# Layer 0 head attention: block products on TensorE after block transposes on VectorE, in place of GpSimd products and VectorE sums

## What was changed

q and k of a tile are spread by 32x32 block transposes on VectorE (windows of 32 columns at a step of 9) so that features lie on partitions; k and q of a token pair are then multiplied on TensorE as products of 9 rows, 32 columns of weights (one token's 16 heads beside 16 zeros) and 16 moving columns, 128 of them a tile, in four 32x32 blocks of the array. GpSimd pads v with masks (two instructions a tile), VectorE transposes it, multiplies the probabilities by the inverse sums and transposes them, and TensorE does 64 products a tile for the values, whose output ScalarE copies in the layout that the projection takes. The trip through DRAM is gone. Block 0's first transpose to features permutes the tokens of a tile to suit, through a product with a rearranged identity. A stage now has four `chain` steps in fixed places, in all 11 stages, so that 45 lie there and 12 behind.

```diff
 CH_START, CH_QKV, CH_MOD, CH_GATES = 3, 1, 3, 1
-CH_SUM, CH_EXPM, CH_TAIL, CH_L1 = 2, 2, 0, 0
...
+CH_HEADS, CH_L1 = 4, 0
+QZW = 2 * HEADS
+QZ = (TOK + 1) * QZW
+VPW = (DH + 1) * QZW
...
+        qz = kexp_flat[:, 0:2 * QZ].rearrange("p (i n) -> p i n", i=2)
+        kd = kexp_flat[:, 2 * QZ:2 * QZ + 2 * HEADS * TOK].rearrange("p (i n) -> p i n", i=2)
+        VB0 = 2 * QZ + 2 * HEADS * TOK
+        vb = kexp_flat[:, VB0:VB0 + 3 * HEADS * TOK].rearrange("p (i n) -> p i n", i=3)
+        VP0 = VB0 + 3 * HEADS * TOK
+        vpad = kexp_flat[:, VP0:VP0 + 2 * VPW].rearrange("p (i n) -> p i n", i=2)
+        OT0 = VP0 + 2 * VPW
+        oT0 = kexp_flat[:, OT0:OT0 + 4 * P].rearrange("p (i c n) -> p i c n", i=2, c=2)
+        def windows(buf, count, step):
+            return bass.AP(buf.tensor, buf.offset, [list(buf.ap[0]), [step, count], [1, TOK]])
...
-                        mm = pe.transpose(ps[0:C, 2 * h + c, (t % HT) * P:(t % HT + 1) * P],
-                                          xn[:, t, c * C:(c + 1) * C], ident[:, :])
+                        dst = ps[0:C, 2 * h + c, (t % HT) * P:(t % HT + 1) * P]
+                        if i == 0:
+                            mm = pe.matmul(dst, xn[:, t, c * C:(c + 1) * C],
+                                           ident[:].rearrange("p (j q s) -> p q j s", q=B, s=4), start=True, stop=True)
+                        else:
+                            mm = pe.transpose(dst, xn[:, t, c * C:(c + 1) * C], ident[:, :])
...
-                def sum_products(t):
-                    pe.wait_ge(qk_prod, t + 1)
+                def head_scores(t):
+                    pe.wait_ge(qk_heads, t + 1)
                     if t < 2:
                         pe.wait_ge(v_sb, 2)
                     else:
                         pe.wait_ge(sub_done, t - 1)
-                    for d in range(DH):
-                        mm = pe.matmul(ps[:, t % 2, 0:HEADS * HEADS], ident[:, :],
-                                       prod_slot[t % 2][:, d * HEADS * HEADS:(d + 1) * HEADS * HEADS],
-                                       start=d == 0, stop=d == DH - 1)
-                        chain(share(CH_SUM, d, DH))
+                    kt = kd[:, t % 2].rearrange("p (t h) -> p t h", h=HEADS)
+                    for m in range(HEADS):
+                        for tau in range(2):
+                            tok = m // 2 * 4 + tau * 2 + m % 2
+                            col = tok * QZW + HEADS * (1 - tau)
+                            for c in range(B):
+                                row = slice(TOK * c, TOK * c + DH)
+                                mm = pe.matmul(ps[TOK * c:TOK * c + TOK, t % 2, m * HEADS:(m + 1) * HEADS],
+                                               qz[row, t % 2, col:col + QZW], kt[row, tok, :],
+                                               start=tau == 0, stop=tau == 1)
+                        if m == HEADS // 2 - 1:
+                            chain(1)
                     mm.then_inc(s_ps, 1)
...
+                def head_values(t):
+                    pe.wait_ge(heads_norm, t + 1)
+                    pe.wait_ge(v_heads, t + 1)
+                    if t:
+                        pe.wait_ge(gated1, t)
+                    else:
+                        pe.wait_ge(gate_sb, T)
+                    vt = vb[:, t % 3].rearrange("p (j s n) -> p j s n", s=2, n=TOK)
+                    for j in range(8):
+                        for tau in range(2):
+                            for c in range(B):
+                                row = slice(TOK * c, TOK * c + TOK)
+                                mm = pe.matmul(ps[row, 2, (tau * 8 + j) * HEADS:(tau * 8 + j + 1) * HEADS],
+                                               vt[row, j, tau, :],
+                                               probsT[row, t % 2, j * TOK + tau * HEADS:j * TOK + (tau + 1) * HEADS],
+                                               start=True, stop=True)
+                    mm.then_inc(o_ps, 1)
+                def head_project(t):
+                    pe.wait_ge(oT_sb, t + 1)
+                    if t == 0:
+                        pe.wait_ge(ld_w[n], 16 * 3)
+                    for c in range(2):
+                        mm = pe.matmul(ps[:, 2, 0:D], oT0[:, t % 2, c, :], wp[:, 0, c, :], start=c == 0, stop=c == 1)
+                    mm.then_inc(pr_ps, 1)
...
                 for st in range(0 if n else ATT0):
                     if 0 <= st - 3 < T:
-                        o_transpose(st - 3)
-                    if st < T:
-                        sum_products(st)
-                    if 0 <= st - 3 < T:
-                        project(st - 3)
+                        head_project(st - 3)
                     if st == 0:
                         for i in range(T):
                             spread_gates(i)
                             chain(share(CH_GATES, i, T))
-                    elif st < EXPM:
-                        for i, e in enumerate(EXPM_AT[st]):
-                            expm(e, share(CH_EXPM, i, len(EXPM_AT[st])))
+                    chain(1)
+                    if st < T:
+                        head_scores(st)
                     else:
-                        chain(CH_TAIL)
+                        chain(1)
+                    chain(1)
+                    if 0 < st < EXPM:
+                        for e in EXPM_AT[st]:
+                            expm(e, 0)
+                    chain(1)
+                    if 0 <= st - 2 < T:
+                        head_values(st - 2)
                     if st == ATT0 - 2:
                         ln_transpose(2 * n + 1, 0)
...
-                def sum_probs(t):
+                def split_qk(t):
+                    v.wait_ge(qkv_sb, t + 1)
+                    if t == 0:
+                        v.wait_ge(pads_zero, 1)
+                    if t >= 2:
+                        v.wait_ge(s_ps, t - 1)
+                    v.transpose(qz[:, t % 2, HEADS:HEADS + TOK * QZW].rearrange("p (t w) -> p w t", w=QZW)[:, 0:HEADS, :],
+                                windows(qkv[:, t, 0:D], HEADS, DH))
+                    v.transpose(kd[:, t % 2].rearrange("p (t h) -> p h t", h=HEADS),
+                                windows(qkv[:, t, D:2 * D], HEADS, DH)).then_inc(qk_heads, 1)
+                def split_v(t):
+                    v.wait_ge(v_padded, t + 1)
+                    if t >= 3:
+                        v.wait_ge(o_ps, t - 2)
+                    count = DH + 1 if t < 3 else DH
+                    v.transpose(vb[:, t % 3].rearrange("p (t d) -> p d t", d=HEADS)[:, 0:count, :],
+                                vpad[:, t % 2, 0:count * QZW].rearrange("p (d w) -> p d w", w=QZW)).then_inc(v_heads, 1)
+                def normalise_probs(t):
                     v.wait_ge(exp_done, t + 1)
-                    link(v.tensor_reduce(rowmax[:, t % 2, :], by_head(probs[:, t % 2, :]), AX.X, ALU.add))
+                    p = by_head(probs[:, t % 2, :])
+                    link(v.tensor_reduce(rowmax[:, t % 2, :], p, AX.X, ALU.add))
                     link(v.reciprocal(rinv[:, t % 2, :], rowmax[:, t % 2, :]))
-                def weigh_heads(t):
-                    prod = prod_pv[t % 2].rearrange("p (h d k) -> p h d k", h=HEADS, d=DH)
+                    link(v.tensor_tensor(p, p, rinv[:, t % 2, :].unsqueeze(2).to_broadcast([P, HEADS, HEADS]), ALU.mult))
                     if t >= 2:
-                        v.wait_ge(o_stored, 16 * B * (t - 1))
-                    v.wait_ge(pv_prod, t + 1)
-                    dst = o_heads[:, t % 2].rearrange("p (h d) -> p h d", h=HEADS)
-                    for i in range(2):
-                        hs = slice(HC * i, HC * i + HC)
-                        link(v.tensor_reduce(dst[:, hs], prod[:, hs], AX.X, ALU.add))
-                        chain(share(CH_EXPM, i, 2))
-                    v.tensor_tensor(dst, dst, rinv[:, t % 2, :].unsqueeze(2).to_broadcast([P, HEADS, DH]),
-                                    ALU.mult).then_inc(heads_out, 1)
+                        v.wait_ge(o_ps, t - 1)
+                    v.transpose(probsT[:, t % 2, 0:HEADS * HEADS],
+                                probs[:, t % 2, 0:HEADS * HEADS]).then_inc(heads_norm, 1)
...
@@ -1019,21 +1079,20 @@
                 for st in range(0 if n else ATT0):
-                    if 1 <= st <= T:
-                        sum_probs(st - 1)
-                    if st < T:
-                        chain(CH_SUM)
-                        shift_scores(st)
                     if 0 <= st - 3 < T:
                         gate1(st - 3)
-                    if 1 <= st <= T:
-                        weigh_heads(st - 1)
-                    elif st == 0:
+                    if st == 0:
                         chain(CH_GATES)
-                    elif st < EXPM:
-                        chain(CH_EXPM)
+                    chain(1)
+                    if st < T:
+                        split_qk(st)
+                        chain(1)
```

(155 more changed lines are left out.)

1 line of the change is left out of this document (removed).

## What the kernel has to compute

```python
q, k, v = (qkv[:, :, 0], qkv[:, :, 1], qkv[:, :, 2])      # each n, t, h, d = 32, 32, 16, 9
attn = jnp.einsum('nthd,ntkd->nthk', q * scale, k)        # 16 x 16 for each token
attn = jax.nn.softmax(attn, axis=-1)
out = jnp.einsum('nthk,ntkd->nthd', attn, v)
out = out.transpose(0, 2, 1, 3).reshape(n, t, d)
return out @ proj_w + proj_b
...
U, _ = jnp.linalg.qr(P)                                   # 144 x 64, for the rotation
R = expm(A)                                               # A: 16 skew matrices, 64 x 64
```

## Baseline

| what | value |
|---|---|
| time, median of 3 | 548.41 us |
| the profiled execution, time / span | 549.85 us / 547.7 us |
| granted TensorE clock, mean | 0.81 |
| busy: TensorE, VectorE, ScalarE, GpSimd | 392.0, 358.2, 127.9, 165.7 us |
| chain of waits, by engine | TensorE 44%, VectorE 42%, issue 5%, ScalarE 4%, GpSimd 2%, DMA 1% |
| first product sum of a head stage (line 517) begins | at 59.3 us |
| `modulate` of the first half for block 0's MLP ends | at 264.4 us |
| VectorE in 96 to 178 us, busy | 12.8 to 13.7 us of each 13 or 14 us |
| granted clock in the same stretch, by slice of 13 or 14 us | 0.50 to 0.78 |

### Profiler output for the unedited kernel

The page is one execution under the profiler, slowest core; times in us unless marked ns, Lnnn a source line. Parts: engine busy times, 40 slices in busy tenths (PEclk is TensorE's granted clock), DMA queues, the critical chain, the costliest instruction groups (busy, mean ns, idle before and its releaser), DMA issues.

```text
span 547.7 us, 8503 instructions
## 1 busy us (share of the span) xinstructions
PE 392.0 (72%) x3201; PEld 261.0 (48%) x3201; DVE 358.2 (65%) x1134; ACT 127.9 (23%) x222; POOL 165.7 (30%) x167
## 2 busy tenths in 40 slices
PE   4599966427272685465799678477688938887797
PEld 3355745326162574454345554255335724455447
DVE  6642358999999798984546885877655163576311
ACT  1021123000010111120233003675221303673230
POOL 3101684370816454501101423501300112142102
PEclk9995677657575876876699959689999958899599
DMA  9705600001010101010000030000000000000001
GB/s 207 154 1 127 133 0 2 7 5 12 1 12 0 12 7 12 7 14 11 0 0 2 1 81 1 0 2 2 1 0 2 1 0 0 1 4 1 1 0 43
DMA packets 26952, 11.88 MB, mean 22 GB/s; under 512 B 22120, under 2 KB 25696, under 8 KB 26832
## 3 DMA queue, kind: packets, MB, share of 16 engines
q1 hardware_dynamic: 25708, 10.69, 9.7%
q10 hardware_dynamic: 1204, 0.66, 0.6%
HBM read 9.64 MB, written 1.70 MB: 21 GB/s over the span
## 4 chain that ended last, share of the span: by engine, by line
PE 44%; DVE 42%; issue 5%; ACT 4%; POOL 2%; DMA 1%; SPq 0%; DVEq 0%; POOLq 0%; ACTq 0%
PE ps L267 10%; PE ps L268 8%; DVE fcol L708 7%; DVE fcol L723 6%; PE ps L280 4%; PE ps L517 4%; PE ps L657 4%; PE ps L426 3%; DVE kexp L984 3%; PE ps L345 3%; PE ps L546 2%; DVE xn L848 2%; DVE rowmax L951 1%; DVE Pm L711 1%; PE ps L356 1%
## 5 line engine op out<-in xcount | busy, mean ns | idle before, releaser
L1289 POOL TENSOR_TENSOR x<-x,delta 128x144 f32<-128x144 f32 x48 | 23.5, 493 | 124.0 <-DVE delta L1008 65.6
L280 PE MATMUL ps<-W,ident 64*64 64x66 f32 x128 | 17.9, 276 | 54.1 <-DVE W L726 53.7
L280 PEld LDWEIGHTS ps<-W,ident 64*64 64x64 f32 x128 | 12.9, 172 | 65.9 <-DVE W L726 60.0
L267 PE MATMUL ps<-xmT,w 128*128 128x512 f32 (+1 forms) x60 | 35.4, 674 | 8.3 <-DVE xmT L863 8.3
L1314 POOL TENSOR_TENSOR kexp<-probs,qkv 128x2304 f32<-128x2304 f32 x4 | 24.4, 6093 | 47.2 <-ACT probs L1208 47.2
L1352 POOL COPY vexp<-qkv 32x144 f32<-32x144 f32 x64 | 24.0, 375 | 43.4 <-ACT qkv L1159 39.7
L1208 ACT ACTIVATE probs<-probs 128x512 f32<-128x512 f32 (+1 forms) x24 | 13.5, 561 | 97.3 <-DVE probs L955 87.3
L1314 POOL TENSOR_TENSOR hT<-probs,qkv 128x2304 f32<-128x2304 f32 x4 | 24.4, 6097 | 35.5 <-ACT probs L1208 29.9
L657 PE MATMUL ps<-w,hT 128*128 128x144 f32 (+1 forms) x240 | 34.7, 304 | 0.0
L426 PE MATMUL ps<-ident,xn 128*72 128x128 f32 x96 | 18.9, 363 | 21.0 <-DVE xn L848 17.3
L1159 ACT COPY qkv<-ps 128x432 f32<-128x432 f32 x24 | 12.2, 517 | 90.5 <-PE ps L268 90.5
(11 more groups left out here) (174 smaller groups left out, 927.1 us busy)
## 6 DMA issues: line engine op xcount, KB each, us to landing
kexp<-rot_w_dram SPq DMA_DIRECT2D x1, 2560.0 KB, 19.5
w<-fc_w_dram SPq DMA_DIRECT2D x6, 360.0 KB, 5.9
hT<-ada_w_dram SPq DMA_DIRECT2D x3, 540.0 KB, 6.4
wq<-qkv_w_dram SPq DMA_DIRECT2D x3, 270.0 KB, 5.5
x<-x_in_dram ACTq DMA_DIRECT2D x1, 576.0 KB, 7.5
o_scratch<-kexp SPq DMA_DIRECT2D x32, 18.0 KB
o<-o_scratch SPq DMA_DIRECT2D x8, 72.0 KB, 1.9
out_dram<-x SPq DMA_DIRECT2D x2, 288.0 KB, 2.4
```

The costliest lines, as they stand in the source:

```text
L267: pe.matmul(dst, lhs(0, k0), rhs(0, k0), start=True, stop=False)
L280: mm = pe.matmul(ps[0:R, 7, ROW2 * i:ROW2 * i + stop - k], ident[0:R, k + i:k + i + 1].to_broadcast([R, R]), src[:, k:stop], start=True, s ...
L1289: g.tensor_tensor(x[:, t, :], x[:, t, :], delta[:, t % 4, :], ALU.add).then_inc(done, 1)
```

## A guess before measuring

The prediction took VectorE, much of its busy time stretched by GpSimd's products, to bound the head stages. It summed 548 us less 3 (head stages) and 10 (fewer steps in the MLPs) to 535 us, range 508 to 558.

## Measured

The kernel now needs 4.8% more time.

The kernel went from 548.45 us to 575.06 us (medians of 4 runs each, 548.41 to 549.88 and 572.41 to 579.10); the ratio is 1.0485, 95% interval 1.0419 to 1.0550. It is 26.6 us slower. The profiled execution took 574.23 us with a span of 572.3 us, 24.6 us more than before's 547.7.

The account below looks back on a forecast made before the run.

Parts of the forecast that it names:

- VectorE is held off by GpSimd's products, about 55 us: Head stages: GpSimd's long products stretch VectorE's 64x1 column instructions, 46 us excess and some 10 us more on later steps.
- 64 small products take at least 1.7 us: Head stages, TensorE: each group of 64 new small products takes at least 1.7 us, from 16 products in 0.42 us.
- A stage runs in series and takes 17 to 18 us, some 20 with expm or the dearer steps; so the head stages end 2 to 5 us sooner: Each head stage runs serially, 17 to 18 us, some 20 with expm or dearer later steps, against 20 to 24 before.
- The terms listed: One head stage: four steps (2.16 each alone), transposes 1.4, two 64-product groups 1.7 each, scaling 1.3, copy 0.9, projection 0.6 us.
- Three closing stages take about 16 us each: Last three head stages, now with four QR steps each: about 16 us instead of shorter ones.
- Ten steps fewer behind the head stages give 10 us: MLPs of blocks 0 and 1: ten QR steps fewer, about 1 us each where on the path, 10 us.
- Strongest way to the other side, 576 us, by 64-product groups of 3.4 us at the lower clock: Eight head stages: TensorE's clock stays near 0.50, three exposed groups a stage add 41 us; slower overall given 0.25.

## Afterwards

### Why the prediction was wrong

Main cause of the measured 26.6 us: in the new order of a head stage TensorE and VectorE take turns. VectorE, idle for 35.6 us of the head stages before, was idle for 106.8; TensorE waited 66.5 us in the head stages for VectorE's transposes of q, k and the probabilities, each of which stood behind a QR step that it did not need. With VectorE's order alone altered, the same instructions took 533.2 us (522.1 in the fastest execution) instead of 575.1, less than the kernel before, and these waits 16.7 us. A second part, not run together with the first, so that the two can't be added: ten QR steps were moved into three closing stages that have little else to do; with them alone put back into the MLPs the kernel took 560.8 us, 14.3 less. The time that VectorE got back from GpSimd's products, which was real, went into this.

Point by point:

- *VectorE is held off by GpSimd's products, about 55 us.* Right. With eight ninths of these products left out for six of eight tiles, the kernel before took 494.4 us, 55 less. After the change the stretched instructions took 201 and 211 ns instead of 1,273 and 1,327. In the trace of before one sees it happen (start, length, engine, line, operation):

```profile
113.01 6.08 POOL L1314 TENSOR_TENSOR hT<-probs,qkv 128x2304 f32<-128x2304 f32 x1 [11.84 <-ACT probs L1208]
...
114.11 5.00 DVE L708 SCALAR_TENSOR_TENSOR fcol<-W,RD,neg_below 64x1 f32<-64x1 f32 x1
...
119.06 5.34 POOL L1328 TENSOR_TENSOR kexp<-qkv 128x2304 f32<-128x2304 f32 x1
119.23 0.27 DVE L715 SCALAR_TENSOR_TENSOR W<-ps,fcol,W 64x65 f32<-64x65 f32 x1
...
119.60 4.81 DVE L723 SCALAR_TENSOR_TENSOR fcol<-W,RD,neg_below 64x1 f32<-64x1 f32 x1
```

  The instruction of line 708 ends as the first product ends (119.1), that of line 723 as the second does (124.4). Both read two tensors from SBUF; line 715, one of whose tensors lies in PSUM, starts while the second product runs and takes 0.27 us. The Trainium skill, "SBUF — State Buffer", section "SBUF: two separate sides", says that VectorE instructions with two SBUF inputs and GpSimd instructions that read SBUF take one shared pair of ports in turn, each for its whole length; the trace agrees, with these 5.00, 4.81 and 0.27 us.
- *64 small products take at least 1.7 us.* Right: 1.90 and 1.95 us, at a granted clock of 0.50 (1.2 of 2.4 GHz).
- *A stage runs in series and takes 17 to 18 us, some 20 with expm or the dearer steps; so the head stages end 2 to 5 us sooner.* This is the step that failed. The mechanism was right, a stage does run in series; the size was off. The eight stages took 183.9 us, 23.0 each and not some 19, which is 32 us in all; with the closing ones the head stages ended 38.6 us later. (The terms listed add to 16.2 us, and not to the 17 to 18 stated.) The largest miss is expm. It got 2 to 3 us at most in that "some 20"; in stages 1 to 7 its work stands on the chain of waits between the third and the fourth step for 3.1 to 6.5 us, and in all head stages its products make 14.0% of that chain where they made 2.7% before. How much of the time that is worth no run shows, as none left expm out. Next, TensorE's work was priced as in stretches of before that were granted the full clock, 1.00 (a step alone at 109 us, the products at 384 us; a projection at 134 us took 0.69 us), while after it ran at 0.50 in the stage from 126 us and in the step at 72 us: the projection took 1.33 us instead of 0.6, a step alone 2.41 instead of 2.16. On VectorE the q and k transposes took 1.9 us instead of 1.4, the scaling 1.6 instead of 1.3. ScalarE's copies came out shorter, 0.45 instead of 0.9.
- *Three closing stages take about 16 us each.* They took 56.9 us together instead of 48, and 28.0 before. Taking ten of their twelve steps out made the head stages 28.3 us shorter, 2.8 us a step: there was nothing to hide them behind.
- *Ten steps fewer behind the head stages give 10 us.* Near: 14.0 us (0.4, 6.5 and 7.1).
- *Strongest way to the other side, 576 us, by 64-product groups of 3.4 us at the lower clock.* The time came out beside it, 575.1, by luck and not on this way. The clock did stay low, and these groups took 1.9 us all the same; the loss came from the turns and from the moved steps.

The lower clock is not needed to explain the loss: order alone gave 42 us and more than undid it, at a clock of 0.62 in the head stages where the changed kernel had 0.58 and the kernel before 0.70. What part the clock has beside the order stays open: extra products in TensorE's gaps raised it from 0.58 to 0.61 only, with 570.1 us in the fastest execution.

### What to carry to other kernels

Count the handovers of a stage, not only the busy time that a change takes off an engine: where two engines each work in program order, a new product that needs a transpose placed behind an unrelated step waits for that step as well, and swapping the two on the producing engine adds no instruction. Work that ran hidden beside the busy engine has to be priced anew when that engine is relieved, as expm here. Steps of a serial chain belong where the other engine has work that does not depend on them; moved to an empty stretch they cost their full latency, here 2.8 us each. And price each term of a new stage at the clock that this stage will be granted, not at that of the row it was read from.

### What was not expected of the hardware

- The block transposes of q and k on VectorE (float32, from windows of 32 columns at a step of 9) took 1,041 and 1,000 ns for 512 elements a partition, about 2 ns each, where a reduction of 1,152 elements took 1,345 ns, 1.2 ns each.
- TensorE, with extra products busy for 166 us of a head stretch of 236 in place of 132 of 241, was granted 0.61 on average in place of 0.58; the kernel before, busy for 119 of 205 us there with fewer and larger products, was granted 0.70.
- In each of the eight stages TensorE stood for 0.45 to 1.35 us amid the second half of the score products, 5.9 us in all, for nothing that the profile shows; what it was stays open.
